# A recommendation tower: batch tiles of 256, 512, 512, 512 and 256 rows in place of four of 512

**Trace summary.** How to read it: one execution, slowest core, us unless ns; L and a number is a source line. 1 busy time by engine, 2 the same in 40 slices (tenths; PEclk the granted TensorE clock), 3 DMA queues, 4 the chain that set the end, 5 groups by cost and what they waited for, 6 DMA issues and landing times.

```text
span 868.3 us, 14659 instructions
## 1 busy us (share of the span) xinstructions
PE 787.6 (91%) x4048; PEld 284.2 (33%) x4048; DVE 611.5 (70%) x539; ACT 570.0 (66%) x4217; POOL 484.1 (56%) x518
## 2 busy tenths in 40 slices
PE   0356989799998999999998999999998999999988
PEld 0122323233333333333333333333332333333333
DVE  0234678689885667788886567788887457788850
ACT  0010676699966559597766649688775648788862
POOL 6777777777777777527347777617437771000000
PEclk9988899999999999999999999999999899999999
DMA  8311311111111111001001111101001110000000
GB/s 314 121 27 26 101 27 27 28 27 29 28 26 28 27 29 27 21 10 28 15 15 28 26 30 27 27 6 29 18 13 27 27 29 7 1 2 1 1 1 0
DMA packets 18495, 27.83 MB, mean 32 GB/s; under 512 B 8864, under 2 KB 9136, under 8 KB 17776
## 3 DMA queue, kind: packets, MB, share of 16 engines
q0 software_dynamic: 16384, 16.81, 8.6%
q1 hardware_dynamic: 1312, 8.53, 2.6%
q10 hardware_dynamic: 720, 1.58, 0.5%
HBM read 26.87 MB, written 0.01 MB: 31 GB/s over the span
## 4 chain that ended last, share of the span: by engine, by line
PE 83%; POOL 7%; ACT 4%; issue 4%; DVE 2%; DMA 0%; ACTq 0%
PE proj L579 36%; PE z_ps L593 18%; PE proj L582 13%; POOL rows L362 7%; PE desk_ps L613 7%; PE proj L554 3%; PE desk_ps L620 3%; ACT prod_x L434 3%; PE proj L569 2%; DVE prod L509 1%; ACT v_lone L421 1%; PE proj L613 1%; DVE prod_x L522 1%; PE proj L620 0%; ACT z_sb L440 0%
## 5 line engine op out<-in xcount | busy, mean ns | idle before, releaser
L362 POOL DMA_INDIRECT rows<-tbl,ids_sb x512 | 483.4, 944 | 235.3 <-issue 154.2
L434 ACT ACTIVATE prod_x<-prod_x 128x64 f32<-128x64 f32 x2048 | 489.8, 241 | 84.1 <-DVE prod_x L522 53.7
L509 DVE TENSOR_TENSOR prod<-proj,vT 128x1024 f32<-128x1024 f32 x352 | 416.2, 1216 | 107.5 <-PE proj L579 107.1
L434 ACT ACTIVATION_READ_ACCUMULATOR prod_x<-prod_x 128x1 f32 x2048 | 384.5, 188 | 0.0
L579 PE MATMUL proj<-vT,w_sb 64*128 64x512 f32 x1408 | 364.9, 626 | 18.2 <-DVE prod L509 7.1
L579 PEld LDWEIGHTS proj<-vT,w_sb 64*128 64x128 f32 x1408 | 127.8, 191 | 215.4 <-issue 92.8
L522 DVE TENSOR_TENSOR prod_x<-proj,rows 128x1024 f32<-128x1024 f32 x128 | 155.8, 1218 | 52.6 <-PE proj L582 52.2
L593 PE MATMUL z_ps<-prod,sel 128*32 128x512 f32 x1472 | 176.8, 598 | 0.0
L582 PE MATMUL proj<-w_sb,vT 64*128 64x512 f32 x512 | 138.5, 617 | 0.0
L421 ACT ACTIVATE v_lone<-vT 64x512 f32<-64x512 f32 x64 | 40.2, 628 | 109.5 <-DVE vT L496 108.7
L496 DVE COPY vT<-proj 128x1024 f32<-128x1024 f32 (+1 forms) x40 | 40.4, 1009 | 66.4 <-PE proj L554 66.4
(11 more groups left out here) (25 smaller groups left out, 59.0 us busy)
## 6 DMA issues: line engine op xcount, KB each, us to landing
rows<-tbl,ids_sb POOLq DMA_INDIRECT x512, 2.4
w_sb<-w_cols SPq DMA_DIRECT2D x1, 2944.0 KB, 23.2
w_sb<-w_cols SPq DMA_DIRECT2D x1, 1920.0 KB, 15.7
w_sb<-w_cols SPq DMA_DIRECT2D x1, 1408.0 KB, 10.9
w_sb<-w_cols SPq DMA_DIRECT2D x1, 1024.0 KB, 7.4
w_sb<-w ACTq DMA_DIRECT2D x1, 1024.0 KB, 4.8
w_sb<-w ACTq DMA_DIRECT2D x1, 512.0 KB, 6.0
w_sb<-w_cols SPq DMA_DIRECT2D x1, 384.0 KB, 3.1
```

What stands on the lines that cost most here:

```text
L362: pool.indirect_dma_start(rows[:, turn % GROUP_RING, blk, at:at + EMBED], None, tables[field], bass.IndirectOffsetOnAxis(ap=ids_sb[:, FIRS ...
L434: last = act.activation(x, x, ACT.Copy, accum_out=z_x[:, blk, at + p:at + p + 1])
L509: dve.tensor_tensor(prod[:, n % PROD_RING, :, 0:width(t)], proj[RING.index(("U", t, u)) % PROJ_RING][:, :, 0:width(t)], target, ALU.mult). ...
```

**Old kernel.**

| | before |
|---|---|
| median of 3 runs | 868.92 us (865.91 to 869.03) |
| the profiled execution: time, span | 870.07 us, 868.3 us |
| TensorE busy | 787.6 us, 91% of the span |
| VectorE busy | 611.5 us, 70% |
| ScalarE busy | 570.0 us, 66% |
| GpSimd busy | 484.1 us, 56% |
| mean granted TensorE clock | 0.976 |

**Reference program.**

```python
e = jnp.stack([tbl_0[ids[:, 0]], ..., tbl_31[ids[:, 31]]], axis=1)   # 2048 x 32 x 64
p, q = e[:, ids_x, :], e[:, ids_y, :]                               # 496 pairs
z = jnp.einsum('bpj,bpj->bp', jnp.einsum('bpi,pij->bpj', p, w), q)
h = jnp.concatenate([z, dense_ctx], axis=1)                         # 2048 x 512
h = jnp.maximum(h @ W_top1 + b_top1, 0.0)                           # 512 x 512
h = jnp.maximum(h @ W_top2 + b_top2, 0.0)                           # 512 x 256
y = h @ W_top3                                                      # 256 x 1
```

**Modification.** The batch is cut into tiles of 2, 4, 4, 4 and 2 blocks. In a narrow tile two column units share one slot of `proj` and `prod` and one product instruction where their operands allow it. The cross sums `z_x` and the first two banks of `z` get a second buffer by turns, and `h2` moves into the banks of `z`; the ring of cross products shrinks from four to three. Tower parts stand behind the sums at ends of visits without turns, spread over the whole tile. In the last tile the first layer of the tower starts with three of its four banks, its results are kept in the slots of `proj`, and VectorE does half of the activations and half of the last copy of `z`.

```diff
-TILE_BLOCKS = [4, 4, 4, 4]
+TILE_BLOCKS = [2, 4, 4, 4, 2]
+PACK = [BLOCKS // b for b in TILE_BLOCKS]
+PACKS = [COLUMNS // p for p in PACK]
...
-    out, credit, stop = [], 0.0, COLUMNS - (VISIT if t == 0 else 2)
-    for n, u in enumerate(COLUMN_UNITS):
-        out.append(u + (None,))
+    out, credit, stop = [], 0.0, PACKS[t] - {0: VISIT, TILES - 1: 2 * VISIT}.get(t, 2)
+    for n in range(PACKS[t]):
+        out.append(("pack", n))
...
-GROUP_RING, PROJ_RING, PROD_RING, CROSS_RING = 3, 3, 8, 4
+GROUP_RING, PROJ_RING, PROD_RING, CROSS_RING = 3, 3, 8, 3
...
-TOWER_VISITS = [1, 2, 3, 4, 5, 7, 9, 11]
+TOWER_FROM = 2
...
-        for k in range(TWINS - 2, -1, -2):
+        by = 2 * PACK[t]
+        for k in range(TWINS - by, -1, -by):
...
-        spots = [s for s in mids if s[0] == t and s[1] > 1]
-        for n, v in enumerate(TOWER_VISITS):
-            towers[spots[v]] = ("M", t - 1, n - 1) if n else ("F", t - 1, 0)
+        spots = [s for s in ends if s[0] == t and s not in turns][TOWER_FROM:]
+        for n in range(MLP + 1):
+            spot = spots[n * (len(spots) - 1) // MLP]
+            towers.setdefault(spot, []).append(("M", t - 1, n - 1) if n else ("F", t - 1, 0))
+    towers.setdefault(ends[-2], []).append(("F", TILES - 1, 0))
...
-        z_x = sb("z_x", [P, BLOCKS, P])
+        z_x = sb("z_x", [P, 2, BLOCKS, P])
-        z_sb = sb("z_sb", [P, ZBANKS, TB])
+        z_head = sb("z_head", [P, 2, 2, TB])
+        z_tail = sb("z_tail", [P, ZBANKS - 2, TB])
-        h2_sb = sb("h2_sb", [P, H2 // P, TB])
...
+        def z_free(t, G):
+            return (t - 1) * MLP if G < 2 else (t - 1) * MLP + H1 // P
...
-                wait(act, s_flip, t)
+                wait(act, s_flip, t - 1)
...
+                    for n in range(x[1] * PACK[t], (x[1] + 1) * PACK[t]):
+                        last = project_column(into[:, :, columns(t, n)], t, *COLUMN_UNITS[n])
...
+            def first_layer_of_last(t):
+                pe.wait_ge(s_prod, UNIT0[TILES])
+                pe.wait_ge(s_z, t * CROSS_BANK + CROSS_BANK - 1)
+                pe.wait_ge(s_flat, t + 1)
+                for n in range(H1 // P):
+                    for G in (0, 1, CROSS_BANK):
+                        first_layer(t, n, G)
+                z_whole(t)
+                pe.wait_ge(s_z_v, 1)
+                for n in range(H1 // P):
+                    first_layer(t, n, CROSS_BANK - 1).then_inc(s_tower, 1)
...
```

More of the change, by code:

```diff
@@ L48 @@
 QUADS = COLUMNS // 2
+PACK = [BLOCKS // b for b in TILE_BLOCKS]
+PACKS = [COLUMNS // p for p in PACK]
+PACK0 = [sum(PACKS[:t]) for t in range(TILES + 1)]
 VISIT = 4
@@ L53, with members, needs, first @@
 MLP = H1 // P + H2 // P + 1
[L56 to L63, removed]
+def members(t, x):
+    return COLUMN_UNITS[x[1] * PACK[t]:(x[1] + 1) * PACK[t]]
+def needs(t, x):
+    if x[0] == "cross":
+        return {x[1]}
+    out = set()
+    for kind, a, m in members(t, x):
+        out |= {a, m} if kind == "twin" else set(range(GROUP * a, GROUP * a + GROUP))
+    return out
 def tile_units(t):
-    start = {g: min(n for n, u in enumerate(COLUMN_UNITS) if u[:2] == ("twin", GROUP * g)) if t == 0 else 1
-             for g in CROSS}
+    def first(g):
+        return min(n for n, x in enumerate(COLUMN_UNITS) if x[:2] == ("twin", GROUP * g)) // PACK[t]
+    start = {g: first(g) if t == 0 else 1 for g in CROSS}
     queue = [("cross", s, g, blk) for s, g in CROSSES for blk in range(TILE_BLOCKS[t])]
-    out, credit, stop = [], 0.0, COLUMNS - (VISIT if t == 0 else 2)
-    for n, u in enumerate(COLUMN_UNITS):
-        out.append(u + (None,))
+    out, credit, stop = [], 0.0, PACKS[t] - {0: VISIT, TILES - 1: 2 * VISIT}.get(t, 2)
+    for n in range(PACKS[t]):
+        out.append(("pack", n))
         if queue and n >= start[queue[0][2]]:
@@ L91, in nth, with unit_of_pack, unit_of_lone @@
     cross = UNITS[t][u][0] == "cross"
-    before = sum((x[0] == "cross") == cross for x in UNITS[t][:u])
-    return before + (CROSS0[t] if cross else t * COLUMNS)
+    return sum((x[0] == "cross") == cross for x in UNITS[t][:u]) + (CROSS0 if cross else PACK0)[t]
+def unit_of_pack(t, n):
+    return UNITS[t].index(("pack", n))
 def unit_of_column(t, n):
-    return [u for u, x in enumerate(UNITS[t]) if x[0] != "cross"][n]
+    return unit_of_pack(t, n // PACK[t])
 def last_use(t, m):
-    return UNIT0[t] + max(u for u, x in enumerate(UNITS[t]) if m in needs(x))
+    return UNIT0[t] + max(u for u, x in enumerate(UNITS[t]) if m in needs(t, x))
 def last_cross(t, g):
     return UNIT0[t] + max(u for u, x in enumerate(UNITS[t]) if x[0] == "cross" and x[2] == g)
+def unit_of_lone(t, h):
+    return unit_of_column(t, COLUMN_UNITS.index(("lone", h, None)))
 def lone_before(t, h):
@@ L112, in lone_before, with turned_for @@
         t, h = t - 1, -1
-    return UNIT0[t] + UNITS[t].index(("lone", h + 1, None, None)) if t >= 0 else -1
-def turned_for(x):
-    return max(TWINS - m for m in needs(x))
+    return UNIT0[t] + unit_of_lone(t, h + 1) if t >= 0 else -1
+def turned_for(t, x):
+    return max(TWINS - m for m in needs(t, x))
 def slot_order():
@@ L124, in slot_order @@
     for x in UNITS[0]:
-        if x[0] != "lone" and x[:3] not in at:
-            at[x[:3]] = slots
-            slots += GROUP if x[0] == "cross" else 1
+        for w in [x[:3]] if x[0] == "cross" else members(0, x):
+            if w[0] != "lone" and w not in at:
+                at[w] = slots
+                slots += GROUP if w[0] == "cross" else 1
     return at, slots
@@ L132, with part_of_pack, pack_quad @@
 W_CUTS = [0, 6, 22, 44, 74, W_SLOTS]
+def part_of_pack(t, n):
+    pack = range(n // PACK[t] * PACK[t], (n // PACK[t] + 1) * PACK[t])
+    return sorted(pack, key=lambda i: -1 if COLUMN_UNITS[i][2] is None else COLUMN_UNITS[i][2]).index(n)
+def pack_quad(N):
+    t = max(t for t in range(TILES) if PACK0[t] <= N)
+    return t * QUADS + ((N - PACK0[t] + 1) * PACK[t] - 1) // 2 + 1
 def w_group(x):
@@ L174, in place @@
         return UNIT0[t] + u
[L177 to L181, removed]
+    visits = [(t, n) for t in range(TILES) for n in range(PACKS[t]) if n % VISIT == VISIT - 1 or n == PACKS[t] - 1]
+    ends = [(t, unit_of_pack(t, n)) for t, n in visits]
     turns = {}
@@ L184, in schedule @@
         limit = ends[-1]
-        for k in range(TWINS - 2, -1, -2):
-            first = min(u for u, x in enumerate(UNITS[t]) if turned_for(x) > k)
+        by = 2 * PACK[t]
+        for k in range(TWINS - by, -1, -by):
+            ks = tuple(range(k, k + by))
+            first = min(u for u, x in enumerate(UNITS[t]) if turned_for(t, x) > k)
             spot = max(s for s in ends if place(*s) <= place(t, first) - LEAD and s < limit and s not in turns)
-            for m in (TWINS - 1 - k, TWINS - 2 - k):
+            for m in (TWINS - 1 - k for k in ks):
                 assert place(*spot) >= last_use(t - 1, m), (t, k, spot, last_use(t - 1, m), UNIT0[t])
-            turns[spot] = ("T", t, (k, k + 1))
+            turns[spot] = ("T", t, ks)
             limit = spot
@@ L201, in schedule @@
             if t == 0:
-                out += [("T", 0, (k,)) for k in range(turned, turned_for(x))]
-                turned = max(turned, turned_for(x))
+                out += [("T", 0, (k,)) for k in range(turned, turned_for(t, x))]
+                turned = max(turned, turned_for(t, x))
             for h in range(GROUPS):
@@ L206, in schedule @@
                 ready = TWINS - 1 - GROUP * h in done and place(t, u) >= lone_before(t, h) + SUM_LAG
-                if ("L", t, h) not in out and (ready or x[:2] == ("lone", h)):
+                if ("L", t, h) not in out and (ready or u == unit_of_lone(t, h)):
                     out.append(("L", t, h))
@@ L213, in schedule @@
                 cross.append((t, u))
+            if (t, u) not in ends:
                 continue
[L215 to L223, removed]
+            for q in quads:
+                add_quad(out, *q)
+            last = visits[ends.index((t, u))][1]
+            lo, hi = last // VISIT * VISIT * PACK[t] // 2, (last + 1) * PACK[t] // 2
+            quads = [(t, q) for q in range(lo, hi)]
             if (t, u) in turns:
                 out.append(turns[t, u])
+            out += towers.get((t, u), [])
     out += [("S", *w) for w in cross]
@@ L228, in schedule @@
         add_quad(out, *q)
-    return out + [("F", TILES - 1, 0)] + [("M", TILES - 1, n) for n in range(MLP)]
+    return out + [("M", TILES - 1, n) for n in range(MLP)]
 def add_quad(out, t, q):
@@ L309, in tower_kernel @@
         s_act = sem("tower_activated")
+        s_act_v = sem("tower_activated_by_vector")
+        s_z_v = sem("z_copied_by_vector")
         s_out = sem("out_stored")
@@ L321, in desk, with activated, z, h2 @@
         def desk(t, n):
-            if t < TILES - 1 or n % 2 == 0:
+            if t < TILES - 1 or n == MLP - 1:
                 return desk_ps[:, 0:width(t)]
-            return proj[0][:, 0, 0:width(t)]
```

(173 more changed lines are left out.)

19 lines of the change are left out of this document (10 added, 9 removed).

**Effect.** New time over old: 0.9841, so faster.

The changed kernel takes 854.22 us (median of 4 runs, 853.74 to 855.37) against 868.88 us before (865.91 to 869.03). The ratio is 0.9841, 95% interval 0.9818 to 0.9865: 1.6% shorter, which is clear of the noise though under 2%. The profiled span is 852.7 us.

The account below looks back on a forecast made before the run. TensorE was taken to bound once gathers are ahead. 150 + 185.5 + 2 x 198 + 111.5 = 843, with the end about 17: 860; plus 4 for narrow matmuls and slow clock, less 3 for shared weights: 861 us, range 847 to 875.

Parts of the forecast that it names:

- these waits: TensorE's waits for the copy of the cross sums at three inner towers: gone, some 3.8 us at each.
- the price of a wide tile with its tower: Wide tile about 173 us plus its tower 25, by busy time less towers over four tiles: 198 us, counted twice.
- the second tile count from about 150 us: Start of the second tile in the sum: about 150 us, not 120, as it starves for gathered rows.
- The tile itself: Second tile, wide with half a tower: 185.5 us.
- the two wide tiles behind it: Third and fourth tiles, each wide with a whole tower: 2 x 198 us.
- the last tile: Last narrow tile with a whole tower: 111.5 us.
- The end of the first tile's columns: First tile of 256 rows: columns end near 120 instead of 231 us, with half the work.
- the narrow first tile's early start: First to second tile: the gathers' rate takes most of the early start back; second tile counts from 150, not 120 us.
- the binding gather: Second tile: its tenth pair is gather 144, lands near 183 us, is turned about 33 us into the tile.
- The end after the last product: Kernel's end: from 31.6 us to about 17, by half the sums and tower and an earlier first layer.
- The strongest way to slower: Second tile: stalls in pieces, clock near 0.82, cross ring of three holds products; 880 us. Chance of slower: 0.16.

**Why the prediction was right, and where its sizes were off.**

The prediction was 861 us (847 to 875), faster, and 854.22 us was measured. The direction, the range and the main mechanism held; part of the closeness is luck, as the fourth point shows.

- The main cause of the gain is the second buffer for the cross sums. Put into the kernel before, with the ring of cross products cut from four to three and nothing else, it took the time from 869.05 to 850.85 us, 18.2 us. With one buffer ScalarE stood 10.0 us in each of three tiles until TensorE had turned the old sums, and then did new sums ahead of the copy that the tower needs, so TensorE waited 4.0 us.
- The prediction took these waits away, at some 3.8 us at each of three towers, and left out what the clock made of them. Behind each wait the granted clock fell to 0.50, and the first tower part took 5.37, 6.57 and 6.63 us instead of 3.70. So the three waits cost 5.7, 6.9 and 6.9 us.
- The mis-sized term of its sum is the price of a wide tile with its tower, 198 us. It was worked out from TensorE's busy time before, averaged over four tiles, and that holds matmuls at a low clock: those behind the waits, and above all those of the first tile, whose projections of a twin are busy 99.4 us (0.82 was granted from 65 to 100 us), against 88.5 in each other tile. In the changed kernel a wide tile with its tower took 191.4 us; in the kernel before, waits included, 196.7 and 197.9.
- Errors of opposite sign met in the sum. The prediction let the second tile count from about 150 us. Without a stall that tile takes 179.9 us, as the run with half of its gathers on another queue shows (its first projection is at 138.95 us, that of the next tile at 318.85), and the third tile began at 338.95 us, so it counted from 159: 9 us later than forecast. The tile itself was forecast 5.6 us too long (185.5), the two wide tiles behind it 13.1 us too long together, the last tile 2.3 us too short (111.5 against 113.8). The end of the first tile's columns was put at 120 us instead of 231; the traces have 135.3 instead of 246.5, so both were 15 us too early and their difference was right.
- The step that the narrow first tile's early start is mostly taken back by the rate of the gathers was right, and too mild. TensorE's idle time fell by 13.3 us in the first 100 us and rose by 9.0 us in the next 117, where one wait of 18.1 us stands for rows that GpSimd gathers at 1.25 us each. With four tiles of 512 rows and all else of the change the kernel took 850.39 us: the narrow tiles cost about 3.8 us in net.
- That it is the gathers' rate was shown from two sides. With half of the second tile's gathers on another queue the stall went and the kernel took 832.97 us. With the cross units of the second tile placed later it took 856.93 us, and three waits for rows, 17.8 us in all, replaced the one wait.
- The prediction placed the binding gather at the tenth pair of the second tile (near 183 us); TensorE stopped earlier, at the eighth pair (landed at 164.07 us), because the first cross unit needs all four twins of its group. This changed the place of the stall; moving the cross units showed that it did not set its price.
- The end after the last product was forecast at about 17 us and measured at 17.1. Yet what it brought in net is small: with the narrow tiles gone, the whole change (850.39 us) and the second buffer alone (850.85 us) take nearly the same time. In their traces the end is 28.7 us with the early first layer and 33.2 without, but the last projection ends at 820.0 instead of 817.0 us, so most of the 4.5 us is lost ahead of it. What loses it, the new tower places or the other buffers, was not tested.
- A wait of 4.5 us for rows, early in the last narrow tile, was not foreseen. It stays, at 4.6 us, with half of the second tile's gathers on another queue. In the changed kernel the gathers ahead of it resume only at 719.2 us, behind a cross product that VectorE ends at 718.4 us, and then run at their pace to the landing at 741.2 us; so they started late because their ring of slots was held.
- The strongest way to slower, a slow clock and a short cross ring through the second tile, did not come: the clock was 0.87 from 150 to 217 us but 1.00 from there to 651 us, and the ring of three did not keep the kernel before from its gain of 18.2 us with the second buffer.

**What to carry to other kernels.**

A buffer that an in-order engine must wait for also delays all that is queued behind it; look for the engine that stands at a semaphore (here 10 us of ScalarE) upstream of a small wait on the busy one. A pause of TensorE cost its length and then the slow clock behind it (4.0 us and another 1.7 to 2.9), so price it by the next matmuls' durations too, and take the price of a tile from a stretch without pauses. A smaller first tile starts earlier, but here a source of fixed rate (a gather every 1.25 us) fed the next, larger tile, and the stall moved there: lay the landing times of the source beside the places of first use over two tiles, not one.

**What the runs showed of the hardware.**

A pause of 4.03 us on TensorE was followed by a granted clock of 0.68 and then 0.50 in the next two stretches of 2 us, and eight matmul instructions took 5.37 us instead of 3.70. After pauses of 4.02 and 4.01 us the clock was already at 0.50 when the matmuls began, and the same eight took 6.57 and 6.63 us. In the run with half of the second tile's gathers on another queue, 64 plain transfers of 32 KB were issued from SyncE's queue between 75.7 and 149.8 us, beside GpSimd's gathers, whose own pace stayed at 1.25 us.
